# Mixing the key and receptance operands of a token-shift FFN on chip in every chunk

**Profiler page.** The page is one execution under the profiler, slowest core; times in us unless marked ns, Lnnn a source line. Parts: engine busy times, 40 slices in busy tenths (PEclk is TensorE's granted clock), DMA queues, the critical chain, the costliest instruction groups (busy, mean ns, idle before and its releaser), DMA issues.

```text
span 3655.0 us, 52928 instructions; the slowest of 8 cores (3622.2 to 3655.0 us)
## 1 busy us (share of the span) xinstructions
PE 2785.1 (76%) x13728; PEld 1386.1 (38%) x13728; DVE 2815.5 (77%) x2864; ACT 2449.4 (67%) x3964; POOL 2699.0 (74%) x1224
## 2 busy tenths in 40 slices
PE   5446666879877798778877798678887698777876
PEld 2112222423543344433443345333444235432445
DVE  4656667878878788778788787878787787898855
ACT  4556666677767777577766776677775786676734
POOL 2566677878778877788777887787787787788840
PEclk9667777989989999989989898899998999988988
DMA  7877766656556555756565555655556565565550
GB/s 147 208 171 157 171 144 158 180 153 183 134 179 172 157 161 146 202 151 169 153 174 161 159 174 141 191 151 165 159 150 180 165 173 148 168 172 153 160 138 37
DMA packets 418997, 586.48 MB, mean 160 GB/s; under 512 B 42609, under 2 KB 331278, under 8 KB 409810
## 3 DMA queue, kind: packets, MB, share of 16 engines
q1 hardware_dynamic: 404370, 555.69, 54.5%
q0 software_dynamic: 14336, 27.40, 5.4%
HBM read 439.98 MB, written 180.88 MB: 170 GB/s over the span
## 4 chain that ended last, share of the span: by engine, by line
PE 35%; ACT 21%; DVE 13%; DMA 12%; issue 12%; POOL 4%; SPq 3%; ACTq 1%; DVEq 0%; POOLq 0%
PE p_d L649 23%; DVE s_hall L1365 11%; ACT s_dec L979 8%; PE p_Y L649 6%; PE p_e L649 5%; ACT L979 4%; DMA s_wkb<-wout_bf 4%; POOL s_hb L1563 3%; DMA s_xm<-wk 2%; DMA dl_rows<-s_sp 2%; DMA s_xm<-wr 2%; ACT s_u L1059 1%; POOL s_sp L1554 1%; ACT L1066 1%; DVE s_stat L1413 1%
## 5 line engine op out<-in xcount | busy, mean ns | idle before, releaser
L1563 POOL TENSOR_TENSOR s_hb<-s_hall,s_brep 128x1024 fp32r<-128x1024 f32 x1024 | 2397.0, 2362 | 626.4 <-DVE s_hall L1365 504.6
L1365 DVE TENSOR_TENSOR_SCAN s_hall<-s_dec,s_state,p_B 128x512 f32<-128x512 f32 x2032 | 2439.2, 1259 | 399.4 <-ACT s_dec L979 250.3
L979 ACT ACTIVATE s_dec<-p_e 128x1024 f32<-128x1024 f32 x1024 | 1046.8, 1022 | 736.3 <-PE p_e L649 676.4
L649 PE MATMUL p_Y<-s_hb,s_sel 128*128 128x512 f32 x2048 | 850.5, 507 | 158.4 <-POOL s_hb L1563 158.2
L649 PE MATMUL p_e<-s_x,s_wx 64*128 64x512 bf16 x2048 | 438.5, 421 | 482.1 <-ACT s_dec L979 447.5
L649 PEld LDWEIGHTS p_Y<-s_hb,s_sel 128*128 128x128 f32 x2048 | 390.6, 215 | 325.0 <-issue 269.4
L649 PEld LDWEIGHTS p_e<-s_x,s_wx 64*128 64x128 bf16 x2048 | 110.4, 94 | 875.6 <-issue 875.6
L1554 POOL TENSOR_TENSOR s_sp<-s_f,s_sp 128x1026 bf16<-128x1026 f32 x128 | 272.2, 2127 | 175.9 <-ACT s_sp L1017 175.8
L649 PE MATMUL p_d<-s_xbf,s_win 128*128 128x512 bf16 x896 | 296.2, 426 | 8.2 <-ACT s_u L1059 4.6
L649 PE MATMUL p_d<-s_xbf,s_wz 128*128 128x512 bf16 x1024 | 286.3, 389 | 10.1 <-ACT s_x1T L1125 10.0
L649 PE MATMUL p_d<-s_x1T,s_wkb 128*128 128x512 bf16 x896 | 250.5, 390 | 4.2 <-DMA s_wkb<-wk_bf 4.2
(11 more groups left out here) (133 smaller groups left out, 2790.0 us busy)
## 6 DMA issues: line engine op xcount, KB each, us to landing
s_x<-dl_rows SPq DMA_DIRECT2D x256, 512.0 KB, 7.3
dl_rows<-s_sp SPq DMA_DIRECT2D x128, 512.0 KB, 3.0
dl_rows<-s_sp SPq DMA_DIRECT2D x256, 256.0 KB, 3.5
s_wz<-win_bf SPq DMA_DIRECT2D x128, 256.0 KB, 8.8
s_wx<-wx_bf SPq DMA_DIRECT2D x128, 256.0 KB, 7.4
s_win<-win_bf SPq DMA_DIRECT2D x112, 256.0 KB, 4.4
s_wkb<-wk_bf SPq DMA_DIRECT2D x56, 512.0 KB, 7.5
s_wb<-wr_bf SPq DMA_DIRECT2D x28, 1024.0 KB, 8.2
```

The costliest lines, as they stand in the source:

```text
L649: return pe.matmul(out, lhsT, rhs, start=first, stop=last, skip_group_check=True)
L979: act.activation(flat(dec_of(P)), p_e[:], AF.Exp).then_inc(a_exp, 1)
L1365: dve.tensor_tensor_scan(out=h_of(g, p)[:, j, :], data0=dec_of(P)[:, j, :], data1=s_brep[g // KE % 2][:] if first else p_B[:], initial=s_s ...
L1563: pool.tensor_tensor(out=s_hb[P % 3][:], in0=h_of(g, p)[:], in1=s_brep[g // KE % 2][:].unsqueeze(1).to_broadcast([128, 2, TC]), op=OP.mult ...
```

**Starting point.**

- time, three runs: 3794.04, 3769.52, 3673.27 us (median 3769.52)
- profiled execution, its own time: 3656.58 us
- span of its slowest core: 3655.0 us
- spans of the cores: 3622.2 to 3655.0 us
- mean granted TensorE clock of the cores: 0.884 to 0.891
- busy: TensorE / VectorE / ScalarE / GpSimd: 76% / 77% / 67% / 74% of the span
- chain of waits: PE / ACT / DVE / DMA / issue: 35% / 21% / 13% / 12% / 12%

**Task.**

```python
x = layernorm(x + mamba(x))      # scan over time, 2048 channels x 16 states
x = layernorm(x + ffn(x))

# ffn
x_prev = concatenate([zeros(B, 1, C), x[:, :-1, :]], axis=1)
xr = mu_r * x + (1.0 - mu_r) * x_prev
xk = mu_k * x + (1.0 - mu_k) * x_prev
r = sigmoid(einsum('btc,dc->btd', xr, W_r))
k = einsum('btc,dc->btd', xk, W_k)
out = r * einsum('btc,dc->btd', square(relu(k)), W_v)
```

**Change tried.** The weights are only cast to bf16 and each key or receptance product runs over 8 blocks. The normalised x1 is transposed twice by TensorE into PSUM, once for each operand (xk, xr). ScalarE writes (1 - mu) times the transposed block, one step later in time, to s_mix; VectorE adds mu times the same block from PSUM to it. The scaling in the first chunk goes away. To make room for s_mix, s_sp has one buffer instead of two and s_x three halves instead of two wholes. The core of the diff:

```diff
+    if behind and m in (6, 7):
+        jobs += [("xk", c - 1, 4 * m - 24), ("xk", c - 1, 4 * m - 23)]
     if behind and 1 <= m <= 3:
         jobs += [("out", c - 1, m - 1, 1), ("out", c - 1, m, 0)]
-    if behind and m in (6, 7):
-        jobs += [("x1t", c - 1, k) for k in range(4 * m - 24, 4 * m - 20)]
...
+    if behind and m in (6, 7):
+        jobs += [("xk", c - 1, 4 * m - 22), ("xk", c - 1, 4 * m - 21)]
+    if behind and 8 <= m <= 11:
+        jobs += [("xr", c - 1, 2 * m - 16), ("xr", c - 1, 2 * m - 15)]
...
-UNITS = {"out": 20.5, "x1t": 2, "k": 16, "xp": 16, "xb": 4, "xt": 4, "r": 16, "v": 8, "u": 8, "z": 8, "conv": 4}
+UNITS = {"out": 20.5, "xk": 2, "xr": 2, "k": 8, "xp": 16, "xb": 4, "xt": 4, "r": 8, "v": 8, "u": 8, "z": 8, "conv": 4}
...
-    wk2_bf = scratch("wk2_bf", [8, 128, 2, 1024])
-    wr2_bf = scratch("wr2_bf", [4, 128, 2, 2048])
+    wk_bf = scratch("wk_bf", [8, 128, 1024])
+    wr_bf = scratch("wr_bf", [4, 128, 2048])
...
-    s_sp = [sb(f"s_sp{i}", [128, 4, TC + 2], BF16) for i in range(2)]
+    s_sp = sb("s_sp", [128, 4, TC + 2], BF16)
...
-    s_x = sb("s_x", [128, 2, NP, TC], BF16)
+    s_x = sb("s_x", [128, 3, 4, TC], BF16)
...
-    s_x1T = sb("s_x1T", [128, KD, TC + 2], BF16)
+    s_mix = sb("s_mix", [128, 2, KD, TC + 2], BF16)
...
-    def prep_src(i):
-        return wk[i] if i < 8 else wr[i // 2 - 4][:, (i % 2) * 1024:(i % 2 + 1) * 1024]
...
+            half = 2 * g + h
+            if half >= 3:
+                w.wait_ge(pe_e, 4 * (half - 2))
+            for b in range(2):
+                sync.dma_start(out=s_x[64 * b:64 * b + 64, half % 3],
+                               in_=rows_of(g)[:, 8 * b + 4 * h:8 * b + 4 * h + 4, :]
+                               ).then_inc(d_x[h], 16)
...
-            if c == 0:
-                if m >= 2:
-                    w.wait_ge(a_prep, m - 1)
-                sync.dma_start(out=s_xm[:, m % 4, :], in_=prep_src(m)
-                               ).then_inc(d_prep_in[m % 2], 16)
...
-            if post and m == 7:
-                load_r(0)
-            if post and 12 <= m <= 14:
+            if post and 9 <= m <= 10:
+                load_key(m - 7)
+            if post and m in (6, 7):
+                load_r(m - 6)
+            if post and 11 <= m <= 14:
                 load_v(m - 11)
+            if post and 13 <= m <= 14:
+                load_r(m - 11)
...
-            if c == 0:
-                w.wait_ge(a_prep, m + 1)
-                w.wait_ge(d_prep_out[m % 2], m // 2 * 16)
-                sync.dma_start(out=prep_dst(m), in_=prep_buf(m)).then_inc(d_prep_out[m % 2], 16)
...
-        def key_mix(c, kt):
+        def x_k(c, k):
+            yield from transposed("xk", c, k)
+
+        def x_r(c, k):
+            yield from transposed("xr", c, k)
+
+        def key(c, kt):
             bk, done = claim("k", c, kt)
             if c < LAST:
-                w.wait_ge(d_wk[kt % 2], wk_v(c, kt // 2))
+                w.wait_ge(d_wk[kt // 2 % 2], wk_v(c, kt // 4))
             else:
                 w.wait_ge(d_last_k[kt // 2], 32)
-            w.wait_ge(a_prev, c + 1)
-            count = 2 * KD if c < LAST else KD
-            for j in range(count):
-                k, cur = j % KD, j < KD
-                if c < LAST:
-                    w.wait_ge(*readout("x1t", c, k))
-                else:
-                    w.wait_ge(v_mixk, k + 1)
-                i = mm(bk[:], k_w(c, kt)[:, j * 128:(j + 1) * 128],
-                       s_x1T[:, k, 1:TC + 1] if cur else s_x1T[:, k, 0:TC],
-                       j == 0, j == count - 1)
-                if j == count - 1:
+            for k in range(KD):
+                w.wait_ge(*readout("xk", c, k))
+                i = mm(bk[:], k_w(c, kt)[:, k * 128:(k + 1) * 128], mixed(0, k)[:, 0:TC],
+                       k == 0, k == KD - 1)
...
+        def receptance(c, q, h):
...
+                for k in range(KD):
+                    w.wait_ge(*readout("xr", c, k))
+                    i = mm(bk[:, tb % 2 * 256:tb % 2 * 256 + 256],
+                           mixed(1, k)[:, tb * 128:(tb + 1) * 128],
+                           r_w(c, q)[:, k * 256:(k + 1) * 256], k == 0, k == KD - 1)
+                    if k == KD - 1 and tb == 2 * h + 1:
...
+        def mix_then(name, way, c, k):
...
+            act.activation(mixed(way, k)[:, 1:TC + 1], bank(name, c, k)[:], AF.Copy,
+                           scale=s_mu[:, 3 - 2 * way, k:k + 1]).then_inc(a_mix, 1)
...
-        def prep(i, j):
-            w.wait_ge(d_prep_in[i % 2], (i // 2 + 1) * 16)
-            if i >= 2:
-                w.wait_ge(d_prep_out[i % 2], i // 2 * 16)
-            wide, k0, mu = (128, 0, 2) if i < 8 else (256, i % 2 * 4, 0)
-            k, way = j // 2, j % 2
-            last = j == 1024 // wide * 2 - 1
-            i1 = act.activation(prep_buf(i)[:, way, k * wide:(k + 1) * wide],
-                                s_xm[:, i % 4, k * wide:(k + 1) * wide], AF.Copy,
-                                scale=s_mu[:, mu + way, k0 + k:k0 + k + 1])
-            if last:
-                i1.then_inc(a_prep, 1)
...
+            if post and m in (7, 8):
+                mix_then("xk", 0, c - 1, 4 * m - 26)
+                mix_then("xk", 0, c - 1, 4 * m - 25)
+            if post and 9 <= m <= 12:
+                mix_then("xr", 1, c - 1, 2 * m - 18)
+                mix_then("xr", 1, c - 1, 2 * m - 17)
...
+            if post and m in (6, 7):
+                mix_then("xk", 0, c - 1, 4 * m - 24)
+                mix_then("xk", 0, c - 1, 4 * m - 23)
...
+        def mix(name, way, c, k):
+            w.wait_ge(a_mix, c * 2 * KD + way * KD + k + 1)
+            dve.scalar_tensor_tensor(out=mixed(way, k)[:, 0:TC], in0=bank(name, c, k)[:],
+                                     scalar=s_mu[:, 2 - 2 * way, k:k + 1], in1=mixed(way, k)[:, 0:TC],
+                                     op0=OP.mult, op1=OP.add).then_inc(read_sem(name, c, k), 1)
+
+        def mixes(c, m, late, i):
+            if live(c - 1) and m in (6, 7) and late:
+                mix("xk", 0, c - 1, 4 * m - 24 + i)
+            if live(c - 1) and m in (7, 8) and not late:
+                mix("xk", 0, c - 1, 4 * m - 26 + i)
+            if live(c - 1) and 9 <= m <= 12 and not late:
+                mix("xr", 1, c - 1, 2 * m - 18 + i)
...
+            if c == 0 and 12 <= m < 16:
+                i = m - 12
+                pool.dma_start(out=wk_bf[2 * i:2 * i + 2], in_=wk[2 * i:2 * i + 2]).then_inc(d_cast_k, 16)
+            if c == 1 and m < 4:
+                pool.dma_start(out=wr_bf[m], in_=wr[m]).then_inc(d_cast_r, 16)
```

More of the change, by code:

```diff
@@ L215, in build_program @@
     d_cast_v = sem("d_cast_v")
-    d_prep_in = [sem(f"d_prep_in{i}") for i in range(2)]
-    d_prep_out = [sem(f"d_prep_out{i}") for i in range(2)]
+    d_cast_k = sem("d_cast_k")
+    d_cast_r = sem("d_cast_r")
     d_xbf = sem("d_xbf")
@@ L228, in build_program @@
     d_rows_in = sem("d_rows_in")
-    d_keep_wx = [sem("d_keep_wx0"), sem("d_keep_wx1")]
+    d_keep_wx = [sem(f"d_keep_wx{i}") for i in range(3)]
     d_wx = [sem("d_wx0"), sem("d_wx1")]
     d_rows = sem("d_rows")
-    d_x = sem("d_x")
+    d_x = [sem("d_x0"), sem("d_x1")]
     d_wko = sem("d_wko")
@@ L259, in build_program @@
     a_prev = sem("a_prev")
+    a_mix = sem("a_mix")
     a_relu = sem("a_relu")
@@ L295, in wk_v @@
     def wk_v(c, i):
-        return (c * 6 + i + 1) * 16
+        return (c * 4 + i + 1) * 16
     def bank(*key):
@@ L331, in k_w, with r_w, mixed @@
     def k_w(c, kt):
-        return s_wk[kt % 2] if c < LAST else flat(s_x[:, kt // 4, kt % 4 * 2:kt % 4 * 2 + 2])
-    def r_w(c, q, j):
         if c < LAST:
-            return s_wb[:, j * 256:(j + 1) * 256]
-        return last_r(q)[:, j * 256:(j + 1) * 256]
+            return s_wkb[:, kt % 4 * 1024:kt % 4 * 1024 + 1024]
+        if kt < 6:
+            return s_x[:].rearrange("p a b t -> p (a b t)")[:, kt * 1024:kt * 1024 + 1024]
+        return flat(s_hb[2][:]).bitcast(BF16)[:, kt % 2 * 1024:kt % 2 * 1024 + 1024]
+    def r_w(c, q):
+        return s_wb[:, q % 2 * 2048:q % 2 * 2048 + 2048] if c < LAST else last_r(q)
     def last_r(q):
         return flat(s_dec[:, q] if q < 3 else s_f[:, 0:2]).bitcast(BF16)[:, 0:2048]
-    def x1_row(k):
-        return s_xm[:, k // 2, k % 2 * TC:(k % 2 + 1) * TC]
     def v_w(c, q):
         return s_wk[q % 2] if c < LAST or q < 2 else flat(s_hb[q - 2][:]).bitcast(BF16)
+    def mixed(way, k):
+        return s_mix[:, way, k, :]
     def h_of(g, p):
@@ L415, in keep_wx @@
             w.wait_ge(v_wx, i + 1)
-            sync.dma_start(out=wx_bf[:, i * 4096:(i + 1) * 4096], in_=flat(s_x[:, i % 2])
-                           ).then_inc(d_keep_wx[i % 2], 16)
+            sync.dma_start(out=wx_bf[:, i * 2048:(i + 1) * 2048], in_=flat(s_x[:, i % 3])
+                           ).then_inc(d_keep_wx[i % 3], 16)
         def rows_out(g):
-            sp = s_sp[g % 2]
+            sp = s_sp
             w.wait_ge(g_split, g + 1)
             if g >= 2:
```

(142 more changed lines are left out.)

100 lines of the change are left out of this document (34 added, 66 removed).

**Estimate beforehand.** The scan was taken to pace steady chunks, TensorE's dense work only tiles 11 to 15. From 3656 us, less 100 (first chunk) and 60 (seven chunks), about 3500; predicted 3505 us, range 3430 to 3590.

**After the run.** Faster: a run takes 4.8% less time than it did.

The changed kernel takes 3505.22 us (median of 4 runs, 3490.24 to 3517.81). The ratio to the kernel before is 0.9522 (95% interval 0.946 to 0.9585). The ratio compares undisturbed runs; both medians, 3505.22 us and the 3721.39 us of the kernel before measured beside it, have runs in them in which one die ran longer at a lower granted clock. The profiled spans are 3655.0 and 3491.4 us, 163.6 us apart.

The account below looks back on a forecast made before the run.

Parts of the forecast that it names:

- the main reason: First chunk: weight scalings and waits for their loads, in ScalarE's queue that also computes the decays, go; 100 us less.
- 24 to 25 us a tile: First chunk, 16 tiles in 499 us before: expected tile time once the 192 scalings are gone, 100 us less.
- Matmuls against mixes: Steady chunks: halved matmuls against added transposes, copies and mixes; net 8 to 10 us a chunk, 60 us for seven.
- The net in the key tiles: Key tiles of the steady chunks: TensorE's release gains nothing, the mixes cost about 1 us a tile.
- TensorE's release buys nothing: Key tiles, 24 us each: the scan sets the pace, so halving the matmuls there gains no time.
- Tiles 11 to 15 were to fall 3 us each: Receptance and value tiles, where TensorE's dense work was taken as the limit: 24 us instead of 27.
- The feared bank wait: Rival's claim: mixes in the scan's queue hold PSUM banks until VectorE has read them, delaying every tile.
- The prediction's rival: First chunk stays bound by casts and low clock, mixes delay tiles beyond the matmuls' gain: 3740 us; slower 0.04.
- its prices: Rival's costs, 11 and 5 us a chunk, on top of tile delays; sixteen VectorE mixes were put at 11 us.
- a few us: Tail of the kernel: expected to change by only a few us.

**Why the time came out as predicted, and where the reasons did not.**

The time forecast was 3505 us and the median is 3505.22 us. The size was right, the main reason was not. That the two agree within 1 us is luck: the forecast's own sum gives 3496 us, the four runs lie between 3490 and 3518 us, and errors of its terms cancelled. "Tile m" is below the stretch that ends with GpSimd's operation on s_sp in slot m; times are of the slowest core where no other is named.

**Main cause.** 90 of the 164 us between the profiled spans come from the first chunk, 499.0 us before and 409.4 after, and there from the DMA traffic of the scaled weights and from the order in which the scan's rows are loaded. Before, each tile of this chunk loaded 0.5 MB of raw weights and stored 0.5 MB of scaled ones. With twelve of those 16 loads and stores left out and all scalings kept, the chunk takes 435.1 us: 64 us. With the scalings of these twelve pieces left out as well it takes 434.4 us, and with the scan's rows also loaded in two parts, the second behind the tile's other loads, as the change does, 411.1 us: 23 us.

Two waits for loads stand in this chunk, one behind the other. In the kernel before, ScalarE waits 102.3 us for raw weights, in the queue that computes the decays, and TensorE 137.5 us for the decays. Behind that lies a second one: 128 KB of convolution weights, issued behind 1 MB of rows, landed 10.7 us after issue. In the kernel before TensorE waited only 1.6 us for them, as it was held up for the decays anyway; where ScalarE's wait is gone, TensorE stands for them, and the scan's matmuls stand behind it in the same queue.

| chunk 0, us | slowest core | median of the cores | ScalarE waits for raw weights | TensorE waits for convolution weights |
|---|---|---|---|---|
| before | 499.0 | 483.7 | 102.3 | 1.6 |
| raw weights loaded a tile earlier | 497.9 | 472.0 | 0.0 | 78.7 |
| 160 of 192 scalings left out, traffic kept | 492.0 | 448.7 | 4.9 | 78.2 |
| rows in two parts alone | 482.1 | 470.0 | 94.7 | 0.0 |
| 12 of 16 loads and stores left out | 435.1 | 426.5 | 19.8 | 16.4 |
| the same, and their scalings | 434.4 | 427.1 | 13.1 | 27.4 |
| the same, and rows in two parts | 411.1 | 403.6 | 18.0 | 6.3 |
| the changed kernel | 409.4 | 404.9 | 0.0 | 10.7 |

The chunk becomes short only where both waits do (the waits are of the slowest core). Not tried was to take both away with all the traffic kept, so how much of the 64 us is these two waits and how much the bytes in other ways stays open. The Trainium skill, DMA: Bandwidth & Descriptors, section Queues, rings and completion order, says that each DMA engine takes one queue's descriptors in ring order and goes round between queues packet by packet. The landing times agree: with half of the rows moved behind them on the same queue the convolution weights landed 4.9 us after issue and not 9.6, and in the tail x landed after 17.4 us beside casts on GpSimd's queue and after 8.3 without them.

**The step that failed.** The prediction put 100 us down to the 76.0 us of scaling and the 102.3 us that ScalarE waited for raw weights, "in the queue that also computes the decays". Leaving out 160 of the 192 scalings with the traffic kept gave 7 us in that chunk (492.0) and a ratio of 0.9992. Loading the raw weights a tile earlier gave 1 us (497.9), and without the traffic the scalings were worth 0.7 us. ScalarE's waits covered another: when they went, TensorE waited for the convolution weights, 78 us in sum, and tiles 5 to 11 took 33 to 37 us. This holds for the slowest core, which sets the time. Without the scalings six of the eight cores took 439 to 451 us, with 36 to 44 us of waits for the convolution weights, while cores 2 and 3 took 492 and 486 us, with 78 and 71 us; on the median core the scalings and their waits were thus worth 35 of 79 us. The prediction named the casts' traffic only as what would keep the gain down. Right was that this chunk, longer than later ones that do more, had slack to lose; its estimate of 24 to 25 us a tile came out as 25.6.

**Matmuls against mixes: 60 us forecast, 47 measured.** Chunks 1 to 6 gave 58.8 us and chunk 7 took back 12.0. Of the chunks 1 to 6 the tiles 6 to 15, in which the matmuls are halved, gave 66 us, 11 a chunk where 8 to 10 were forecast; with sixteen blocks put back into each product they are as long as before, 1558 against 1556 us in the six chunks. Tiles 0 to 5 took back 7.5 us. Tiles 1 to 5 of chunk 1 alone rose by 13 us, while the receptance weights are now cast there; whether the casts do it was not tried. The scan's rows in two parts, alone in the kernel before, made tiles 0 to 5 shorter by 18 us. The net in the key tiles (9 to 11 of the middle chunks) was as forecast, 1.0 us longer each (23.6 to 24.6). But its two parts were both under-estimated. "TensorE's release buys nothing" there was wrong: with the sixteen blocks put back these tiles take 25.7 us, so halving is worth 1.1 us a tile and 71 us in all. And the two mixes of such a tile cost 1.8 us, more than their 0.74 us each: without VectorE's mixes it takes 22.8 us. Over the whole kernel they cost 66.5 us, less than the 94.1 us that they are busy. Tiles 11 to 15 were to fall 3 us each; tile 11 rose by 1.0, the others fell by 0.4, 2.7, 1.0 and 4.5. Tiles 7 and 8, for which nothing was forecast, fell 2.3 and 4.0 us. Neither doubling the matmuls (25.2 and 24.3 us) nor loading the rows in parts in the kernel before (27.6 and 28.1 us) moves that; what is left is, above all, the new place of the transposes, once four in a row and now in pairs around other work, which was not tried alone.

**The feared bank wait is real.** The prediction's rival said that a PSUM bank is held until VectorE has read it. In chunk 7 TensorE waits 5.06 us for such a bank in each of two tiles, 6 and 7, and these grew from 22.9 and 23.4 to 26.9 and 27.1 us. VectorE is the smaller part of it: without its mixes the wait is still 3.44 us, for ScalarE's copy, which is also paced by the scan, and the tiles take 25.9 and 25.3 us. In the middle chunks, where the input projections stand between the transposes, tile 6 grew by 1.0 us only. The rival's 3740 us do not follow from its prices: 11 and 5 us in each of seven chunks are 112 us on top of 3656.

**The tail: "a few us" forecast, 23.4 measured.** 15.1 of them lie between the end of the last scan tile and the first residual add behind it, 37.5 to 22.4 us. Before, 8 MB of fp32 weights, key and receptance, were cast on GpSimd's queue beside the load of x, which landed 23.1 us after issue; now bf16 weights are loaded behind it, and it lands in 8.3. With most of the casts put back that stretch is 32.3 us. Another 7.5 us are the last two scan tiles, 62.1 to 54.6 us, with half their receptance matmuls: with the sixteen blocks put back they take 62.3 us.

So three sizes, 100, 60 and a few, came out as 90, 47 and 23, and their errors cancelled. On the median of the eight cores they are 79, 58 and 23 us: how the 164 us divide depends by some 10 us on the core that is read.

**What to carry to other kernels.**

The idle time in front of a row tells who came last, not what is won without it: behind waits of 102 us in one queue stood others of 78 us in another, which only a run without the first ones showed. Before crediting a removed piece of work with its time, take its busy time, its waits and its traffic away one at a time, and read all cores: without the scalings the median core gained 35 us in the first chunk, and the slowest, which counts, 7. When TensorE's one queue carries both a paced scan and dense work, a small load of the dense work that lands late, or a PSUM bank freed from an engine that is itself paced by the scan, stalls both: look at what was issued ahead of them.

**What the runs showed of the hardware.**

A 128 KB load behind 1 MB of rows on the same queue landed 9.6 to 10.7 us after issue, and with half of the rows moved behind it 4.9 to 5.2 us without the traffic of the scaled weights and 7.6 us beside it. Chunk 0 moved 164 GB/s in both kernels (499 us and 410 us, DMA share 0.73 and 0.72), so about 82 MB against 67 MB, with a quarter of the DMA engines' time free. The rate is no fixed limit, though: without twelve of the loads and stores the same bytes took 434.4 us with the rows whole (159 GB/s) and 411.1 us with the rows in two parts (168 GB/s). TensorE's granted clock was 0.71 of the full in chunk 0 before and 0.74 after, against 0.93 in the middle chunks of either. It does not tell these kernels apart: without the traffic and the scalings but with the rows whole the chunk ran at 0.74 too and took 25 us longer than in the changed kernel. What the step from 0.71 to 0.74 was worth no run shows.
